# Each 1024-wide exponential issued as two of 512 columns, with one release for both banks

## The diff under test

Each exponential over the two banks of a slot becomes two, one for each bank. The count that tells TensorE that the slot is free goes up after the second of them, once, as before.

```diff
@@ exps(i, t), ScalarE @@
                     src = slot_banks(("S", i, t, j))
                     if j == 0 and TT * i + t >= RING:
                         act.wait_ge(sm["pv_done"], TT * i + t - RING + 1)
-                    act.activation(probs[:, 2 * (t % RING) + j, :], src, ACT.Exp, scale=SCALE).then_inc(sm["slot_done"], 1)
+                    for a in range(2):
+                        ins = act.activation(probs[:, 2 * (t % RING) + j, a * SB:(a + 1) * SB], src[:, a * SB:(a + 1) * SB],
+                                             ACT.Exp, scale=SCALE)
+                    ins.then_inc(sm["slot_done"], 1)
```

## The computation

```python
h = (U * s @ Vt)[x]                                # 2 x 2048 rows of 256
q = relu(layernorm(h) @ Wq.T + bq)                 # 16 heads of 16
k = relu(keys @ Wk.T + bk); v = relu(values @ Wv.T + bv)     # 1024 rows
attn = softmax(einsum('bhsd,bhtd->bhst', q, k) / sqrt(16))   # over t
a = einsum('bhst,bhtd->bhsd', attn, v)             # then transposed and reshaped
h = h + a + layernorm(h)
h = h + moe(layernorm(h))                          # 8 experts, top 1, capacity 512
```

## Where the time went without the edit

| What | Value |
|---|---|
| Median of 3 runs | 983.61 us (982.95 to 984.37) |
| The profiled execution's own time | 981.07 us |
| Its span in the trace | 979.3 us |
| TensorE busy | 823.4 us (84%) |
| VectorE busy | 776.0 us (79%) |
| ScalarE busy | 616.4 us (63%), 794 instructions |
| GpSimd busy | 222.3 us (23%) |
| Maxima on VectorE (L1231) | 639.9 us, 1024 of them |
| Exponentials on ScalarE (L1040) | 498.4 us, 512 of them |

### One profiled run, no edit

The page is one execution under the profiler, slowest core; times in us unless marked ns, Lnnn a source line. Parts: engine busy times, 40 slices in busy tenths (PEclk is TensorE's granted clock), DMA queues, the critical chain, the costliest instruction groups (busy, mean ns, idle before and its releaser), DMA issues.

```text
span 979.3 us, 15627 instructions
## 1 busy us (share of the span) xinstructions
PE 823.4 (84%) x5826; PEld 310.1 (32%) x5826; DVE 776.0 (79%) x1519; ACT 616.4 (63%) x794; POOL 222.3 (23%) x284
## 2 busy tenths in 40 slices
PE   5797859999999999779999999999999929723781
PEld 3442312333332222222222232222322204623661
DVE  3429749999998988559999999999999868662352
ACT  3413648888889688557888888888887825122220
POOL 6105312221111302222111000000000154435264
PEclk9856879999999999789999999999999978555796
DMA  4401422121212111212211011010116492894671
GB/s 140 151 0 56 135 68 67 46 77 53 72 38 67 51 49 55 71 60 87 100 54 38 19 49 36 26 40 18 55 47 88 75 138 79 198 273 158 220 272 58
DMA packets 58444, 82.84 MB, mean 85 GB/s; under 512 B 13462, under 2 KB 42008, under 8 KB 58370
## 3 DMA queue, kind: packets, MB, share of 16 engines
q1 hardware_dynamic: 48496, 58.40, 22.2%
q0 software_dynamic: 7424, 21.88, 6.3%
q10 hardware_dynamic: 2450, 1.58, 0.5%
HBM read 40.02 MB, written 41.75 MB: 83 GB/s over the span
## 4 chain that ended last, share of the span: by engine, by line
PE 60%; DVE 10%; DMA 4%; ACT 4%; issue 4%; POOL 2%; SPq 1%; POOLq 0%; DVEq 0%; ACTq 0%
PE ps L774 23%; PE ps L764 19%; PE ps L752 14%; DVE mx L1231 2%; ACT probs_area L1040 1%; DMA res_area<-in_L_ffn_b 1%; PE ps L913 1%; DVE stats L1309 1%; POOL out_h L601 1%; ACT pay_area L974 1%; DMA q_dram<-early 1%; PE ps L842 1%; DMA vaug<-rd_dram 1%; DVE rt L1133 1%; DVE rt L1135 1%
## 5 line engine op out<-in xcount | busy, mean ns | idle before, releaser
L1231 DVE TENSOR_REDUCE mx<-ps 128x1 f32<-128x512 f32 x1024 | 639.9, 682 | 84.3 <-PE ps L752 83.1
L1040 ACT ACTIVATE probs_area<-ps 128x1024 f32<-128x1024 f32 x512 | 498.4, 1028 | 158.8 <-PE ps L764 158.7
L764 PE MATMUL ps<-qst,kst 64*128 64x512 bf16 x2048 | 272.9, 384 | 26.7 <-ACT early L990 20.4
L774 PE MATMUL ps<-probs_area,vaug 128*32 128x512 f32 x2048 | 277.8, 615 | 1.3 <-ACT acc L1048 0.7
L752 PE MATMUL ps<-kst,qst 64*128 64x512 bf16 x1024 | 235.8, 396 | 21.3 <-DMA qst<-mrow 10.7
L752 PEld LDWEIGHTS ps<-kst,qst 64*128 64x128 bf16 x1024 | 73.0, 95 | 310.9 <-DVE mx L1231 214.9
L764 PEld LDWEIGHTS ps<-qst,kst 64*128 64x128 bf16 x2048 | 96.4, 96 | 135.1 <-ACT early L990 23.3
L522 POOL CAST mpc<-nmx 128x16 bf16<-128x16 f32 x32 | 6.2, 194 | 582.1 <-DVE nmx L1238 555.1
L774 PEld LDWEIGHTS ps<-probs_area,vaug 128*32 128x32 f32 x2048 | 40.7, 109 | 68.0 <-issue 62.5
L601 POOL DMA_INDIRECT out_h<-res_area,oidx x32 | 31.6, 986 | 35.1 <-DVEq L1430 25.5
L913 PE MATMUL ps<-res_area,vaug 128*128 128x256 f32 x128 | 33.5, 421 | 5.8 <-ACT vaug L1117 5.8
(11 more groups left out here) (168 smaller groups left out, 552.4 us busy)
## 6 DMA issues: line engine op xcount, KB each, us to landing
qst<-q_dram SPq DMA_DIRECT2D x192, 64.0 KB, 2.3
xd_dram<-pay_area POOLq DMA_DIRECT2D x16, 514.0 KB, 3.7
a_dram<-acc SPq DMA_DIRECT2D x16, 512.0 KB, 2.8
q_dram<-early SPq DMA_DIRECT2D x21, 256.0 KB, 2.5
pay_area<-xd_dram SPq DMA_DIRECT2D x4, 1028.0 KB, 5.8
probs_area<-xd_dram SPq DMA_DIRECT2D x4, 1028.0 KB, 7.9
early<-a_dram SPq DMA_DIRECT2D x32, 128.0 KB, 6.2
kst<-k_dram SPq DMA_DIRECT2D x12, 256.0 KB, 3.7
```

The costliest lines, as they stand in the source:

```text
L764: mm = pe.matmul(ps[:, b0 + a, :], kst[p0:p0 + 64, r, hj, t * P:(t + 1) * P], qst[p0:p0 + 64, i % 4, r, j, :], start=(r == 0), stop=(r == 1))
L774: mm = pe.matmul(ps[32 * j:32 * j + 32, PV_BANK, :], vaug[:, hg, (t * HG + j) * 32:(t * HG + j) * 32 + 32], probs[:, 2 * (t % RING) + j // ...
L1040: act.activation(probs[:, 2 * (t % RING) + j, :], src, ACT.Exp, scale=SCALE).then_inc(sm["slot_done"], 1)
L1231: dve.tensor_reduce(mx[:, m % 2, col, half:half + 1], ps[:, MAX_BANK + u % NMAX, :], AX.X, ALU.max).then_inc(sm["max_done"], 1)
```

## On the chip

The edit cost 0.87% of the run time.

The changed kernel takes 992.49 us (median of 9 runs, 987.62 to 994.08); the kernel before, run beside it, takes 982.95 us (9 runs, 979.28 to 985.08). The ratio is 1.0087, with a 95% interval of 1.0063 to 1.0110: it is slower, by about 0.9%.

A forecast was written before the change was run, and what follows sets the result against it. VectorE's row maxima were taken to bound the long middle. At most 1.5 us at the accumulator copies and 1 to 2 us at insertions gave 0.5 to 3.5 us, likeliest 1.9: 985.5 us, range 983.2 to 990.5.

The forecast's parts named there:

- VectorE sets the pace: Middle of the kernel, 500 to 600 us: VectorE busy 99.92 of 100 us with row maxima; ScalarE idles 0.55 us per step.
- Four halves take 2.05 us for the 1.94 us of two wide exponentials: ScalarE, each step: halves of 595 ns overlapping by 0.11 us add 0.11 us, which fits into 0.55 us idle.
- Once in a block the copy of the accumulator narrows the room: ScalarE, beside the 1.10 us copy: idle time shrinks to 0.29 us, second pair ends up to 0.22 us later; 1.5 us at most.
- Some 20 insertions of other work cost 1 to 2 us: Blocks that also turn, embed, square and project: ScalarE insertions hold up scores; 0.11 us counted in half to all of them.
- The danger that was named on the slow side: ScalarE's halves: at full 595 ns without overlap, four take 2.38 us, a copy block 20.1 us for 19.9, total 991 us or more.

## Review

### Why the prediction was wrong

The forecast was 985.5 us for 983.61, a change of 1.9 us in a range of 983.2 to 990.5; the kernel took 992.49 us beside 982.95, and 992.19 us beside 985.12 when both were run again.

The attention runs in 32 blocks of 8 steps. In a step TensorE computes scores into two slots in turn, ScalarE makes exponentials of them and so frees the slots, and VectorE takes row maxima of scores that TensorE computes a second time. Once in a block ScalarE also copies the accumulator, between the exponentials of the first step and those of the second. A plain block is one with no other work in it; there are 17 among the 31 stretches from copy to copy.

- **VectorE sets the pace, and TensorE and ScalarE have some room in an ordinary step.** For ScalarE this held. Halved exponentials in the six steps of a block that are away from the copy left a plain block at 19.98 us (19.99 before) and the time at 983.63 us for 985.12, within the measurement. TensorE has less room: from 500 to 600 us it is shown busy for 100.00 us, and a product that came 0.08 us late left VectorE idle for 0.09 us.
- **Four halves take 2.05 us for the 1.94 us of two wide exponentials.** This held: 2.06 to 2.07 us. The Trainium skill, page "ScalarE: Activation LUTs", section "Rules for kernel authors", gives about 0.83 ns an element; this case's rows agree ((1028 - 595) / 512 = 0.85 ns). The second half of a pair added only about 0.06 us.
- **Once in a block the copy of the accumulator narrows the room, "which mostly fits: 0.05 us for each of 31 blocks".** This is the step that failed. A plain block lost 0.14 us, and one that embeds tokens 0.21 us. The room was read from ScalarE's idle time behind the pair (0.29 us), and not at what TensorE waits for, which was two things. The first product with the values in a block waits for the copy itself. Before, it began 0.19 us after the copy's end, and where it waits it begins 0.14 us after, so the room was 0.05 us. The copy ended 0.13 us later against the scores, and the product came 0.08 us late; this cost most of VectorE's 0.14 us, nearly 0.09. And in the step behind, TensorE needs the second slot: its weights had already waited 0.30 us for ScalarE, hidden by the matmuls in flight. The next 0.17 us weren't hidden, the scores took 1.18 us for 1.03, and VectorE lost the rest. How the 0.14 us divide is read from the traces; no run parts the two.
- **Some 20 insertions of other work cost 1 to 2 us.** The blocks with insertions did lose more than 0.14 us each, but it was not shown to lie at the insertions. With the exponentials wide at the copy and halved elsewhere, 1.7 us remained of the 6.3 us, and the embedding blocks lost nothing (22.33 us, as before); all of the 1.7 us came from five single stretches from copy to copy, the first and the last two among them.
- **The sum and the range.** The terms give 1 to 3.5 us, and no term leads to the 0.5 us at the lower end. The blocks as traced lost 6.3 us, more than three times the forecast; on 983.61 us that alone would be 989.9 us, still inside the range. The rest came from around the blocks and from how much executions vary: those of the kernel before lay between 979.28 and 985.08 us, and the two traces of the change differ by 3.6 us behind the last copy alone.
- **The danger that was named on the slow side.** If a half cost its full 595 ns with no overlap, a block would take 20.1 us and the kernel 991 us or more. Both figures came close, but by chance: the halves did overlap, and four took 2.06 to 2.07 us, not 2.38. (The block was also read as 19.9 us before; it took 19.99, since one of the eight steps is 0.08 us longer than 2.49 us.)

The main cause: the longer exponentials collide with the copy of the accumulator, once in each block. Halving only the exponentials of the two steps around the copy, a quarter of the change, gave a plain block its full loss (20.13 us for 19.99) and 989.40 us for 985.12; leaving only those wide took the whole loss of a plain block away; and shortening the copy from 1.12 to 0.63 us did the same with every exponential halved. In the plain and the embedding blocks, where this is shown, it makes 3.3 us of the 6.3 us.

What stays open: the other 3.1 us. They lie in the six stretches with the squares and the projections and in the last four. Two of these move by over 1 us, in either direction: one took 23.8 us before, 22.5 us after the change and 22.4 us with the halves at the copy alone, the next 23.2, 25.0 and 23.4 us. So the effects don't add up: 2.8 us came with the halves at the copy alone and 1.7 us with those elsewhere alone, and the missing 1.8 us only with both. What moves these blocks wasn't found. And of the 9.5 and 7.1 us between the medians of the two sets of runs, the blocks account for 6.3 and 6.6 us; the intervals, 6.2 to 10.8 us and 3.9 to 9.0 us, don't say whether there is more.

### What to carry to other kernels

Where an engine with idle time is to get more work, don't weigh the work against that idle time in the average step, but look at the one step of the loop that also holds something else, and there at the engine that waits for it. Two readings of the profile of before help. A wait that costs nothing yet says that part of the room is used up: 0.30 us were hidden here, 0.47 us were not. And from the end of the rare instruction to the start of what depends on it there is a shortest time; where the time in the profile is hardly more (0.19 us here, for 0.14), there is no room, though no wait is shown. An additional 0.12 us was free in six steps of eight and cost a plain block 0.14 us in the two around the copy. If such a loss has to be bought back, the rare instruction that crowds the step is as good a place as the one that was changed: half a microsecond off the copy made the doubled exponentials free in the plain blocks. (That kernel left the rearrangement out, so it shows what the time is worth and isn't yet a way to save it.)

### What the runs showed of the hardware

The copy of 512 columns from PSUM took 1.10 to 1.13 us when it wrote every eighth fp32 element, and 0.63 us when it wrote them in order, the same 512 columns read either way. The Trainium skill, page "SBUF — State Buffer", section "Door 1: The DMA port swizzle", says that SBUF has lines of 16 bytes and that each access to a new line pays a penalty; the strided write, 32 bytes from one element to the next, agrees with it, though no run tried another distance.

An instruction next to another on ScalarE affects how long it is shown: halved exponentials lasted 607 ns on average in the kernel that halves only those away from the copy, 635 ns in the one that halves only those beside it, and the copy itself 1.10 and 1.13 us. The pair of slots behind the copy took 2.15 us as four halves, and 2.06 us elsewhere.

A product on TensorE that had to wait for the copy on ScalarE began 0.14 us after the copy's end, within a few ns in nearly every block and in all three traces with halved exponentials around the copy of 1.12 us; where it had not to wait it began 0.19 us after it.
